# V's two parts and its ones side by side in one row: two matmuls a block for the weighted sums of an fp16 two-part attention, where there were three

## The chip, the cores and the metric

One Trainium2 chip, all 8 cores. Each core computes two of the 16 images, independently of the others. The metric is the device time of the slowest core, in microseconds (us). A core has TensorE (PE), VectorE (DVE), ScalarE (ACT), GpSimd (POOL) and a DMA queue fed by SyncE (SP); matmul results land in eight PSUM banks of 512 fp32 a partition, and GpSimd doesn't read PSUM.

## The reference

Group norm, a 1x1 convolution to q, k and v, attention over the 1024 pixels with 8 heads of 64 channels, a projection, and the residual:

```python
xn = ((xg - mean) * jax.lax.rsqrt(var + EPS)).reshape(b, c, t)      # 32 groups
xn = xn * gn_w[:, None] + gn_b[:, None]
qkv = jnp.einsum('oc,bct->bot', qkv_w, xn) + qkv_b[:, None]          # c = 512, t = 1024
q, k, v = jnp.split(qkv.reshape(b * 8, 3 * 64, t), 3, axis=1)
weight = softmax(jnp.einsum('bct,bcs->bts', q * scale, k * scale))   # fp32
a = jnp.einsum('bts,bcs->bct', weight, v)
hh = jnp.einsum('oc,bct->bot', proj_w, a.reshape(b, c, t)) + proj_b[:, None]
return (xf + hh).reshape(b, c, h, w)
```

## The kernel before, in words

Every fp32 operand of a large product is held as two fp16 numbers, a first part (HI) and a second part (LO, the rest), and a product is three matmuls: HI x HI, HI x LO, LO x HI.

A core first loads and splits weights and image 0 ("the head", up to about 70 us). Then comes one loop of 128 steps, `n` = 0 to 127, 64 for each image. A tile is 128 query pixels of one head. In step `n`, each engine does its own piece, in an order that is written out by hand, and semaphores join them:

- TensorE (`scores`, L559): six 64-row matmuls of 512 columns for the scores of tile n+1 and half of n+2, into five rotating banks SC; every fourth step `outputs_transposed` (L619); `transposes` of tile n-1 (L586, two fp32 128x128 into TO); a portion of a filler (L527: 3 to 6 matmuls of 512 columns of the q, k, v or projection products, bank FB); then `weighted_sum(n-4)` (L609).
- ScalarE: `numerators` (L736: exp of the scores into Pr), `numerators_hi` (L747: PHL), every fourth step `outputs_read` (L760), `transposed_hi` (L753: PTE of tile n-1), and for some steps a filler's first parts or, for image 1, `normalised_hi`.
- VectorE: every fourth step `normalised_outputs`, then `row_max` of tile n+1 (L1068, L1069), `transposed_lo` (L1081: PTE of tile n-1), a finished filler's result (L1057 and others), in eight steps of image 0 between 6 and 34 `normalised` (L1033), and where the next banks wrap around, a first half maximum (L1076).
- GpSimd: the second parts of the numerators (L1234) and of fillers, and the outputs' parts.
- SyncE: for each tile a transposing DMA (PTD<-PHL) that turns six of the eight 128-column blocks of the numerators; the other two blocks go through TensorE (PTE). Besides, loads of residuals and stores.

`weighted_sum(n)` multiplies the eight turned blocks (keys) of tile n, as weights, with V of the head, streamed: the products HI x HI and LO x HI with 65 columns, V's first parts and a column of ones, so that the 65th column becomes the softmax denominator, and HI x LO with 64 columns, V's second parts. All 24 add up in the same 65 columns of bank AV. Four tiles (`k` = 0 to 3) share the bank, each with its 65 columns (`SUMS`). Before the first of four, TensorE waits for `on_done`: VectorE has read the four tiles before. `normalised_outputs(count)` waits for the fourth tile's sums, takes the reciprocal of the four denominators and multiplies. First parts of V (`VH`) lie in rows of 72 elements, second parts (`VL`) in an area of their own.

Of the kernel before, what the change touches and what calls it, by code (L numbers as in the profile page):

```python
# [16 lines left out]
F32 = mybir.dt.float32  # L17
F16 = mybir.dt.float16
U32 = mybir.dt.uint32
ALU = mybir.AluOpType  # L20
ACT = mybir.ActivationFunctionType
AX = mybir.AxisListType

CORES = 8
P = 128
HEADS = 8
GROUPS = 32
EPS = 1e-5
HI, LO = 0, 1
# [10 lines left out]
IMAGES = 2  # L40
# [7 lines left out]
PRODUCTS = ((HI, HI), (HI, LO), (LO, HI))  # L48
# [72 lines left out]
NPHL = 4  # L121
ND = 6
DC = ND * 128
VW = 72
SLOTS = 4
NUMBER = {item: F for F, item in enumerate(FILLERS)}

# [26 lines left out]
def finished(n):  # L154

    if not 0 <= n < IMAGES * STEPS:
        return None
    item, _, hi = portion(n // STEPS, n % STEPS)
    return item if hi == 12 else None
# [24 lines left out]
def wraps(n):  # L184


    first, second = banks_of(n)
    return first > second


def tile_of(b, i):

    pair, u = group_of(b, i // 4)
    return pair, 2 * u + (i % 4) // 2, i % 2


def bass_groupnorm_attention_kernel(nc, x, gn_w, gn_b, qkv_w, qkv_b, proj_w, proj_b, out):
    B, C, HH, WW = x.shape
    T = HH * WW
    D = C // HEADS  # L200
    KC = C // P
    PAIRS = HEADS // 2
    ST = T // P
# [9 lines left out]
    with ExitStack() as ctx:  # L213
        def sb(name, shape, dt):
            return ctx.enter_context(nc.sbuf_tensor(name, shape, dt))

        def sem(name):
            return ctx.enter_context(nc.semaphore(name))
# [3 lines left out]
        Wqkv = sb("Wqkv", [P, 2, KC, 3 * C], F16)  # L222
        Wp = sb("Wp", [P, 2, KC, C], F16)
        XN = sb("XN", [P, 2, 2, KC, T], F16)
        V = sb("V", [P, 2, ST * HEADS * VW + ST * C], F16)
        PTD = sb("PTD", [P, NPT, 2, ND, P], F16)
        PTE = sb("PTE", [P, NPT, 2, ST - ND, P], F16)
        PHL = sb("PHL", [P, NPHL, 2, DC], F16)
# [5 lines left out]
        on = sb("on", [P, 4, D], F32)  # L234
# [1 line left out]
        xres = sb("xres", [P, SLOTS, HALF], F32)  # L236
        id32 = sb("id32", [P, P], F32)
        gavg = sb("gavg", [P, P], F32)
        rinv = sb("rinv", [P, 2, 4], F32)
        nmax = sb("nmax", [P, 4], F32)  # L240
        hmax = sb("hmax", [P, 2], F32)
        nbias = sb("nbias", [P, 4], F32)
# [35 lines left out]
            .rearrange("p (m c) -> p m c", c=C)  # L278
        bq, bp = vecs[:, 0:12], vecs[:, 12:16]
        gwb = vecs[:, 16:24].rearrange("p (k c) -> p k c", k=2)  # L280
        VH = V[:, :, 0:ST * HEADS * VW].rearrange("p b (s h d) -> p b s h d", s=ST, h=HEADS)
        VL = V[:, :, ST * HEADS * VW:].rearrange("p b (s h d) -> p b s h d", s=ST, h=HEADS)
        at_flat = AT[:].rearrange("p a b t -> p (a b t)")
        unused = [at_flat[:, m * C:(m + 1) * C] for m in range(8)]             + [PTE[:].rearrange("p a b c t -> p (a b c t)")[:, m * C:(m + 1) * C] for m in range(4)]
        lent = at_flat[:, 4 * T:8 * T].bitcast(F32).rearrange("p (k t) -> p k t", t=T)
# [8 lines left out]
        AV = ctx.enter_context(nc.psum_tensor("AV", [P, HALF], F32))  # L294
# [3 lines left out]
        TOPS_WIDE = SC[:, 4, P:P + 5]  # L298
        GN_TURNED = FB[:, 0:8]
        BIASES_TURNED = TO[:, 0:16]  # L300
        SUMS = AV[:, 0:4 * (D + 1)].rearrange("p (k d) -> p k d", d=D + 1)
        MEANS = AV[:, HALF - KC:HALF]
        TP = TO[:, 0:(ST - ND) * P].rearrange("p (c t) -> p c t", t=P)
        OT = TO[:, HALF - TG:HALF]
# [40 lines left out]
        turned = [sem(f"turned{c}") for c in range(NPT)]  # L345
        av_tile = sem("av_tile")
        ones_set = sem("ones_set")
        av_done = sem("av_done")
        on_done = sem("on_done")
        ot_done = sem("ot_done")  # L350
        at_read = sem("at_read")
# [5 lines left out]
        dve_chain = sem("dve_chain")  # L357
# [13 lines left out]
        def wait(eng, s, value):  # L371

            if value > 0:
                eng.wait_ge(s, value)
# [117 lines left out]
        def _(pe):  # L492
# [96 lines left out]
            def weighted_sum(n):  # L589

                b, i = n // STEPS, n % STEPS
                pair, _, a = tile_of(b, i)
                h, count, k = 2 * pair + a, n // 4, n % 4
                if i == 0:

                    pe.wait_ge(filler_out, QKV_BEFORE[NUMBER["v", b, 7, 0]] + 1)
                    pe.wait_ge(ones_set, 1)
                if k == 0:

                    wait(pe, on_done, count)  # L600

                pe.wait_ge(tl_done, n + 1)
                pe.wait_ge(turned[n % NPT], 16 * (n // NPT + 1))
                for c in range(ST):
                    for pp, pv in PRODUCTS:
                        cols = D if pv == LO else D + 1
                        v = VL[:, b, c, h] if pv == LO else VH[:, b, c, h, 0:D + 1]
                        pt = PTD[:, n % NPT, pp, c, :] if c < ND else PTE[:, n % NPT, pp, c - ND, :]
                        last = nc.tensor.matmul(SUMS[:, k, 0:cols], pt, v,  # L609
                                                start=(c == 0 and pp == pv), stop=(c == ST - 1 and pp == LO))  # L610
                last.then_inc(av_tile, 1)

            def outputs_transposed(count):

                pe.wait_ge(on_done, count + 1)
                wait(pe, at_read, count)
                wait(pe, tl_done, min(4 * count + 8, IMAGES * STEPS))
                for j in range(2):
                    last = nc.tensor.transpose(OT[:, j * P:(j + 1) * P],  # L619
                                               on[:, 2 * j:2 * j + 2, :].rearrange("p a d -> p (a d)"), id32[:])  # L620
                last.then_inc(ot_done, 1)
# [39 lines left out]
            for b in range(IMAGES):  # L661
                for i in range(STEPS):
                    n = b * STEPS + i
# [23 lines left out]
            last = IMAGES * STEPS  # L687
# [23 lines left out]
        def _(act):  # L711
# [76 lines left out]
            def filler_hi(item):  # L788
# [6 lines left out]
                if kind == "v":  # L795
                    hi = VH[:, b, i0, :, 0:D]
                    y = y.rearrange("p (h d) -> p h d", d=D)
# [41 lines left out]
        def _(dve):  # L839
            v = nc.vector  # L840
            chain = Chain(dve, dve_chain)
# [188 lines left out]
            def normalised(k):  # L1030
                kc, cols = part_of(k)
                dve.wait_ge(xh_done, 2 * KC + k + 1)
                v.scalar_tensor_tensor(xc[:, kc, cols], xc[:, kc, cols], slope[:, kc:kc + 1],  # L1033
                                       shift[:, kc:kc + 1].to_broadcast([P, HALF]), ALU.mult, ALU.add) \
                    .then_inc(xy_done, 1)
# [24 lines left out]
            def row_max(b, i):  # L1060
                dve.wait_ge(s_done, b * STEPS + i + 1)
                n, q = b * STEPS + i, i % 4
                if wraps(n):

                    chain(v.tensor_reduce(hmax[:, 1:2], SC[:, banks_of(n)[1], :], AX.X, ALU.max, negate=True))
                    chain(v.tensor_reduce(nmax[:, q:q + 1], hmax[:], AX.X, ALU.min))
                else:
                    chain(v.tensor_reduce(nmax[:, q:q + 1], scores_of(n)[0][1], AX.X, ALU.max, negate=True))  # L1068
                v.tensor_scalar(nbias[:, q:q + 1], nmax[:, q:q + 1], sscale[:, 0:1], LOG_PS, ALU.mult, ALU.add) \  # L1069
                    .then_inc(nb_done, 1)  # L1070

            def first_half_max(n):


                dve.wait_ge(s_done, n)
                chain.later(v.tensor_reduce(hmax[:, 0:1], SC[:, banks_of(n)[0], :], AX.X, ALU.max, negate=True))  # L1076

            def transposed_lo(n):

                dve.wait_ge(th_done, n + 1)  # L1080
                v.tensor_tensor(PTE[:, n % NPT, LO], TP, PTE[:, n % NPT, HI], ALU.subtract) \  # L1081
                    .then_inc(tl_done, 1)

            def normalised_outputs(count):

                dve.wait_ge(av_tile, 4 * (count + 1))
                chain(v.reciprocal(rinv[:, count % 2, :], SUMS[:, :, D]))
                wait(dve, ot_done, count)
                v.tensor_tensor(on[:], SUMS[:, :, 0:D],  # L1089
                                rinv[:, count % 2, :].unsqueeze(2).to_broadcast([P, 4, D]),  # L1090
                                ALU.mult).then_inc(on_done, 1)

            for kc in range(KC):
# [52 lines left out]
            for b in range(IMAGES):  # L1146
                for i in range(STEPS):
                    n = b * STEPS + i
                    if n % 4 == 0 and n >= 8:
                        normalised_outputs(n // 4 - 2)  # L1150
                    if i + 1 < STEPS:
                        row_max(b, i + 1)
                    elif b == 0:
                        row_max(1, 0)
                    if n >= 1:
                        transposed_lo(n - 1)
                    item = finished(n)
                    if item:
                        filler_scaled(item)
                    if b == 0 and i in Y_STEPS:  # L1160
                        normalised(Y_STEPS.index(i))
                    if n + 2 < IMAGES * STEPS and wraps(n + 2):
                        first_half_max(n + 2)
            normalised_outputs(IMAGES * 16 - 2)
            transposed_lo(IMAGES * STEPS - 1)
            for item in DRAIN_FILLERS:
                filler_scaled(item)
            normalised_outputs(IMAGES * 16 - 1)
            for m, item in enumerate(TAIL_FILLERS):
                filler_scaled(item, TAIL_BANKS[m])  # L1170

        @block.gpsimd
        def _(pool):
# [6 lines left out]
            v.memset(ones[:], 1.0).then_inc(consts, 1)  # L1180
            v.memset(VH[:, :, :, :, D:D + 1], 1.0).then_inc(ones_set, 1)
            chain(v.memset(gavg[:], 1.0 / CPG))
# [34 lines left out]
            def filler_lo(item):  # L1217
# [4 lines left out]
                if kind == "v":  # L1222
                    hi, lo = VH[:, b, i0, :, 0:D], VL[:, b, i0]
                    y = y.rearrange("p (h d) -> p h d", d=D)
# [93 lines left out]
```

## Time and profile before

| | |
|---|---|
| median of 2 runs | 467.36 us (465.18 to 469.54) |
| profiled execution, its own time | 466.71 us |
| its span on the slowest core (core 6) | 464.5 us |
| spans of the 8 cores | 457.1 to 464.5 us |
| busy share of the span, core 6 | PE 93%, DVE 75%, ACT 79%, POOL 71% |
| chain that ended last | PE 71%, ACT 8%, DMA 6%, DVE 6% |
| DMA | 67.94 MB, queue 1 78% of 16 engines |

A share of busy time is over the whole span; the loop's two parts have to be read apart. A matmul's row includes its way through the array, so what it costs in a stream is seen in the distance of starts.

### The profile page before, as it was taken

The numbers are of one execution on the slowest core, as the hardware profiler recorded it, in microseconds if no ns is written. First come the engines' busy times: TensorE is split into PE (matmuls) and PEld (weight loads), VectorE is DVE, ScalarE is ACT, GpSimd is POOL, SyncE is SP. The second block draws the span as 40 slices with busy tenths as digits, with TensorE's granted clock in tenths as the row PEclk, the third lists the DMA queues.
The fourth block names the chain that finished last, engine by engine and source line by source line (L and its number), as shares of the span: only waits on it lengthen the run. The fifth ranks groups of instructions, "written<-read, shape, count | busy, mean of one in ns | idle before, by whom it ended". The sixth has DMA issues, their size and how long they took to land.

```text
span 464.5 us, 12801 instructions; the slowest of 8 cores (457.1 to 464.5 us)
## 1 busy us (share of the span) xinstructions
PE 430.1 (93%) x5011; PEld 252.6 (54%) x5011; DVE 346.3 (75%) x694; ACT 366.6 (79%) x547; POOL 331.0 (71%) x296
## 2 busy tenths in 40 slices
PE   1479997999999999999999999999999999999986
PEld 0324552556556556565656665666566566555643
DVE  4767967888898887777777887877887778777512
ACT  1573447999999899899988999999998888888600
POOL 1162557789998999788777888788778677768721
PEclk9969999999999999999999999999999999999989
DMA  7965002987998797878878887898888899999873
GB/s 209 247 193 167 1 1 48 158 142 134 145 147 151 120 150 132 136 135 142 126 141 123 141 149 133 137 160 138 137 143 133 164 183 187 197 199 219 166 201 113
DMA packets 208774, 67.94 MB, mean 146 GB/s; under 512 B 201536, under 2 KB 201548, under 8 KB 208716
## 3 DMA queue, kind: packets, MB, share of 16 engines
q1 hardware_dynamic: 208656, 67.13, 78.0%
q8 instruction: 40, 0.66, 0.7%
q14 instruction: 18, 0.15, 0.1%
q10 hardware_dynamic: 60, 0.01, 0.0%
HBM read 12.60 MB, written 4.19 MB: 36 GB/s over the span
## 4 chain that ended last, share of the span: by engine, by line
PE 71%; ACT 8%; DMA 6%; DVE 6%; issue 4%; POOL 3%; SPq 1%; DVEq 0%; ACTq 0%
PE FB L527 25%; PE AV L609 16%; PE SC L559 15%; PE TO L586 7%; ACT Pr L736 4%; PE TO L527 3%; DMA xc<-in_x_dram 2%; POOL PHL L1234 2%; PE TO L619 2%; PE SC L527 2%; DMA out_dram<-xres 2%; DMA PTD<-PHL 1%; ACT PTE L753 1%; PE SC L503 1%; DMA xres<-in_x_dram 1%
## 5 line engine op out<-in xcount | busy, mean ns | idle before, releaser
L1234 POOL TENSOR_TENSOR PHL<-Pr,PHL 128x768 f16<-128x768 f32 x128 | 210.6, 1648 | 51.6 <-ACT PHL L747 50.8
L736 ACT ACTIVATE Pr<-SC,nbias,sscale 128x1024 f32<-128x1024 f32 (+1 forms) x154 | 160.2, 1058 | 28.7 <-DVE nbias L1069 23.6
L1068 DVE TENSOR_REDUCE nmax<-SC 128x1 f32<-128x1024 f32 x102 | 124.6, 1222 | 40.9 <-PE SC L559 39.1
L747 ACT ACTIVATE PHL<-Pr 128x768 f16<-128x768 f32 x128 | 107.9, 843 | 4.1
L559 PE MATMUL SC<-QK 64*128 64x512 f16 x768 | 105.6, 379 | 1.2 <-ACT Pr L736 1.2
L609 PEld LDWEIGHTS AV<-V,PTD 128*128 128x128 f16 x2304 | 86.7, 98 | 33.3 <-DVE on L1089 2.5
L609 PE MATMUL AV<-V,PTD 128*128 128x65 f16 (+1 forms) x2304 | 90.6, 193 | 3.0 <-DMA PTD<-PHL 1.8
L527 PE MATMUL FB<-XN,Wqkv 128*128 128x512 f16 x360 | 91.0, 379 | 1.0 <-DVE yf L1057 1.0
L1081 DVE TENSOR_TENSOR PTE<-TO,PTE 128x256 f16<-128x256 f32 x128 | 53.6, 419 | 24.0 <-ACT PTE L753 22.5
L586 PE MATMUL TO<-id,Pr 128*128 128x128 f32 x256 | 53.9, 292 | 4.3 <-DVE PTE L1081 2.9
L586 PEld LDWEIGHTS TO<-id,Pr 128*128 128x128 f32 x256 | 27.2, 141 | 45.6 <-issue 34.5
L753 ACT ACTIVATE PTE<-TO 128x256 f16<-128x256 f32 x128 | 47.2, 369 | 3.1 <-PE TO L586 2.9
L527 PEld LDWEIGHTS FB<-XN,Wqkv 128*128 128x128 f16 x360 | 34.4, 98 | 27.3 <-DVE yf L1057 2.3
L1229 POOL TENSOR_TENSOR QK<-yf,QK 128x512 f16<-128x512 f32 x32 | 40.2, 1256 | 5.8 <-ACT QK L802 5.8
L609 PE MATMUL AV<-V,PTE 128*128 128x65 f16 (+1 forms) x768 | 44.2, 193 | 0.0
L527 PE MATMUL FB<-Wqkv,XN 128*128 128x512 f16 x144 | 37.5, 400 | 5.0 <-DVE Wqkv L962 5.0
L559 PEld LDWEIGHTS SC<-QK 64*128 64x128 f16 x768 | 27.5, 94 | 25.4 <-ACT Pr L736 2.1
L609 PEld LDWEIGHTS AV<-V,PTE 128*128 128x128 f16 x768 | 31.9, 98 | 0.0
L1069 DVE TENSOR_SCALAR nbias<-nmax,sscale 128x1 f32<-128x1 f32 x128 | 27.4, 214 | 4.5
L1229 POOL TENSOR_TENSOR V<-yf,V 128x512 f16<-128x512 f32 x16 | 18.5, 1158 | 15.8 <-ACT V L802 15.8
L1240 POOL TENSOR_SCALAR xres<-xres,vecs 128x512 f32<-128x512 f32 x16 | 11.1, 692 | 26.1 <-DMA xres<-in_x_dram 26.1
L802 ACT ACTIVATE QK<-yf 128x512 f16<-128x512 f32 x32 | 20.0, 624 | 9.6 <-DVE yf L1057 9.6
(133 smaller groups left out, 429.8 us busy)
## 6 DMA issues: line engine op xcount, KB each, us to landing
xc<-in_x_dram SPq DMA_DIRECT2D x8, 512.0 KB, 6.8
xres<-in_x_dram SPq DMA_DIRECT2D x16, 256.0 KB, 4.1
out_dram<-xres SPq DMA_DIRECT2D x16, 256.0 KB, 3.1
QK<-in_L_conv_qkv_w_dram SPq DMA_DIRECT2D x4, 512.0 KB, 14.9
PTD<-PHL SPq DMA_TRANSPOSE x128, 3.8
QK<-in_L_conv_qkv_w_dram SPq DMA_DIRECT2D x4, 256.0 KB, 10.3
PTD<-in_L_conv_proj_w_dram SPq DMA_DIRECT2D x1, 1024.0 KB, 18.7
bias_rows<-in_L_conv_qkv_b_dram ACTq DMA_DIRECT2D x3, 2.0 KB
```

Of the source, the lines that this page charges most:

```text
L527: ins = nc.tensor.matmul(bank, lhsT, rhs, start=(n == 0), stop=(n == 11))
L559: yield nc.tensor.matmul(SC[:, bank, :], QK[rows, slot, 0, pq, t * P:(t + 1) * P], QK[rows, slot, 1, pk, half * HALF:(half + 1) * HALF], s ...
L586: last = nc.tensor.transpose(TP[:, c - ND, :], Pr[:, n % 2, c * P:(c + 1) * P], id32[:])
L609: last = nc.tensor.matmul(SUMS[:, k, 0:cols], pt, v, start=(c == 0 and pp == pv), stop=(c == ST - 1 and pp == LO))
L736: ins = nc.scalar.activation(Pr[:, n % 2, cols], banks, ACT.Exp, bias=nbias[:, n % 4:n % 4 + 1], scale=sscale[:, 0:1])
L747: nc.scalar.activation(PHL[:, n % NPHL, HI], Pr[:, n % 2, 0:DC], ACT.Copy).then_inc(ph_done, 1)
L753: nc.scalar.activation(PTE[:, n % NPT, HI], TP, ACT.Copy).then_inc(th_done, 1)
L1068: chain(v.tensor_reduce(nmax[:, q:q + 1], scores_of(n)[0][1], AX.X, ALU.max, negate=True))
L1069: v.tensor_scalar(nbias[:, q:q + 1], nmax[:, q:q + 1], sscale[:, 0:1], LOG_PS, ALU.mult, ALU.add) \
L1081: v.tensor_tensor(PTE[:, n % NPT, LO], TP, PTE[:, n % NPT, HI], ALU.subtract) \
L1229: v.tensor_tensor(lo, y, hi, ALU.subtract).then_inc(filler_out, 1)
L1234: v.tensor_tensor(PHL[:, n % NPHL, LO], Pr[:, n % 2, 0:DC], PHL[:, n % NPHL, HI], ALU.subtract).then_inc(pl_done, 1)
```

## The change

V's parts now lie in one row of 136 elements for each head and key block: 64 second parts, 64 first parts, one 1. A matmul with the numerators' first parts as weights streams all 129 columns, which gives the products HI x LO and HI x HI and the denominators side by side; one with the numerators' second parts streams the last 65. A tile's result so has 129 columns, and two tiles share bank AV in place of four. VectorE adds the halves (`tensor_reduce` over the pair) into a new SBUF buffer `both`, signals `av_read`, and multiplies `both` by the reciprocals. The block of VectorE runs for every pair of tiles, at steps n = 6, 8, 10, ...

```diff
-VW = 72
+VW = 136
...
-        V = sb("V", [P, 2, ST * HEADS * VW + ST * C], F16)
+        V = sb("V", [P, 2, ST * HEADS * VW], F16)
...
-        rinv = sb("rinv", [P, 2, 4], F32)
+        rinv = sb("rinv", [P, 2, 2], F32)
+        both = sb("both", [P, 2, D], F32)
...
-        VH = V[:, :, 0:ST * HEADS * VW].rearrange("p b (s h d) -> p b s h d", s=ST, h=HEADS)
-        VL = V[:, :, ST * HEADS * VW:].rearrange("p b (s h d) -> p b s h d", s=ST, h=HEADS)
+        V_ROWS = V[:].rearrange("p b (s h d) -> p b s h d", s=ST, h=HEADS)
+        VL, VH = V_ROWS[:, :, :, :, 0:D], V_ROWS[:, :, :, :, D:2 * D + 1]
...
-        SUMS = AV[:, 0:4 * (D + 1)].rearrange("p (k d) -> p k d", d=D + 1)
+        SUMS = AV[:, 0:2 * (2 * D + 1)].rearrange("p (k d) -> p k d", d=2 * D + 1)
...
-                h, count, k = 2 * pair + a, n // 4, n % 4
+                h, count, k = 2 * pair + a, n // 2, n % 2
...
-                    wait(pe, on_done, count)
+                    wait(pe, av_read, count)
...
                 for c in range(ST):
-                    for pp, pv in PRODUCTS:
-                        cols = D if pv == LO else D + 1
-                        v = VL[:, b, c, h] if pv == LO else VH[:, b, c, h, 0:D + 1]
+                    for pp in (HI, LO) if c == 0 else (LO, HI):
+                        first = 0 if pp == HI else D
                         pt = PTD[:, n % NPT, pp, c, :] if c < ND else PTE[:, n % NPT, pp, c - ND, :]
-                        last = nc.tensor.matmul(SUMS[:, k, 0:cols], pt, v,
-                                                start=(c == 0 and pp == pv), stop=(c == ST - 1 and pp == LO))
+                        last = nc.tensor.matmul(SUMS[:, k, first:2 * D + 1], pt, V_ROWS[:, b, c, h, first:2 * D + 1],
+                                                start=(c == 0 and pp == HI), stop=(c == ST - 1 and pp == HI))
...
-                pe.wait_ge(on_done, count + 1)
+                pe.wait_ge(on_done, 2 * (count + 1))
...
-            def normalised_outputs(count):
-
-                dve.wait_ge(av_tile, 4 * (count + 1))
-                chain(v.reciprocal(rinv[:, count % 2, :], SUMS[:, :, D]))
-                wait(dve, ot_done, count)
-                v.tensor_tensor(on[:], SUMS[:, :, 0:D],
-                                rinv[:, count % 2, :].unsqueeze(2).to_broadcast([P, 4, D]),
+            def normalised_outputs(pair):
+
+                dve.wait_ge(av_tile, 2 * (pair + 1))
+                wait(dve, on_done, pair)
+                chain.later(v.reciprocal(rinv[:, pair % 2, :], SUMS[:, :, 2 * D]))
+                v.tensor_reduce(both[:], SUMS[:, :, 0:2 * D].rearrange("p k (l d) -> p k d l", l=2), AX.X, ALU.add) \
+                    .then_inc(av_read, 1)
+                dve.wait_ge(dve_chain, chain.n)
+                dve.wait_ge(av_read, pair + 1)
+                wait(dve, ot_done, pair // 2)
+                v.tensor_tensor(on[:, 2 * (pair % 2):2 * (pair % 2) + 2, :], both[:],
+                                rinv[:, pair % 2, :].unsqueeze(2).to_broadcast([P, 2, D]),
                                 ALU.mult).then_inc(on_done, 1)
...
-                    if n % 4 == 0 and n >= 8:
-                        normalised_outputs(n // 4 - 2)
+                    if n % 2 == 0 and n >= 6:
+                        normalised_outputs(n // 2 - 3)
...
-            normalised_outputs(IMAGES * 16 - 2)
+            normalised_outputs(IMAGES * 32 - 3)
             transposed_lo(IMAGES * STEPS - 1)
+            normalised_outputs(IMAGES * 32 - 2)
             for item in DRAIN_FILLERS:
                 filler_scaled(item)
-            normalised_outputs(IMAGES * 16 - 1)
+            normalised_outputs(IMAGES * 32 - 1)
```

On TensorE, the sums of tile 14 in step 18, before. PTD and PTE are the turned numerators, `turned4` is the transposing DMA's semaphore:

```order
L609 MATMUL AV<-V,PTD 128x65 [waits turned4,tl_done]
L609 MATMUL AV<-V,PTD 128x64
L609 MATMUL AV<-V,PTD 128x65 x2
L609 MATMUL AV<-V,PTD 128x64
L609 MATMUL AV<-V,PTD 128x65 x2
```

And the same place now:

```order
L609 MATMUL AV<-V,PTD 128x129 [waits turned4,tl_done,av_read]
L609 MATMUL AV<-V,PTD 128x65 x2
L609 MATMUL AV<-V,PTD 128x129
L609 MATMUL AV<-V,PTD 128x65
L609 MATMUL AV<-V,PTD 128x129
```

Tile 14 begins a pair, so its sums now also wait for `av_read`; before, tiles 12 to 15 shared one wait, at tile 12. A tile has 8 matmuls of 129 columns and 8 of 65.

On VectorE, steps 18 and 19 of image 0 and the start of step 20, before. L1087 and L1089 are the block of `normalised_outputs`, L1068 and L1069 the row maximum, L1081 the second parts of the blocks turned by TensorE:

```order
L1068 TENSOR_REDUCE nmax<-SC 128x1 [waits s_done]
L1069 TENSOR_SCALAR nbias<-nmax,sscale 128x1 [waits dve_chain]
L1081 TENSOR_TENSOR PTE<-TO,PTE 128x256 [waits th_done]
L1068 TENSOR_REDUCE nmax<-SC 128x1 [waits s_done]
L1069 TENSOR_SCALAR nbias<-nmax,sscale 128x1 [waits dve_chain]
L1081 TENSOR_TENSOR PTE<-TO,PTE 128x256 [waits th_done]
L1087 RECIPROCAL rinv<-AV 128x4 [waits av_tile]
L1089 TENSOR_TENSOR on<-AV,rinv 128x256 [waits ot_done,dve_chain]
L1068 TENSOR_REDUCE nmax<-SC 128x1 [waits s_done]
```

The same place now:

```order
L1088 RECIPROCAL rinv<-AV 128x2 [waits on_done,av_tile]
L1089 TENSOR_REDUCE both<-AV 128x128
L1094 TENSOR_TENSOR on<-both,rinv 128x128 [waits ot_done,av_read,dve_chain]
L1068 TENSOR_REDUCE nmax<-SC 128x1 [waits s_done]
L1069 TENSOR_SCALAR nbias<-nmax,sscale 128x1 [waits dve_chain]
L1081 TENSOR_TENSOR PTE<-TO,PTE 128x256 [waits th_done]
L1068 TENSOR_REDUCE nmax<-SC 128x1 [waits s_done]
L1069 TENSOR_SCALAR nbias<-nmax,sscale 128x1 [waits dve_chain]
L1081 TENSOR_TENSOR PTE<-TO,PTE 128x256 [waits th_done]
L1088 RECIPROCAL rinv<-AV 128x2 [waits on_done,av_tile]
L1089 TENSOR_REDUCE both<-AV 128x128
L1094 TENSOR_TENSOR on<-both,rinv 128x128 [waits ot_done,av_read,dve_chain]
```

A block of three instructions stands ahead of the row maximum in step 18 too, where none stood, and one of three in place of two in step 20.

## Rows read from the trace of the kernel before

**Rows 1.** Span and granted clock, core 3 and core 6, the profiled one.
```profile
core 3: 459.8 us, clock 1.000
...
core 6: 464.5 us, clock 0.985
```

**Rows 2.** Stretches of the loop, core 6: length, PE, PEld, DVE, ACT, POOL busy (instructions), clock, DMA share, GB/s.
```profile
90.00:150.00 60.00, 57.86 (x785) 35.01 (x783) 51.45 (x97) 58.13 (x88) 54.43 (x43) 1.00 0.84 143
165.00:370.00 205.00, 205.00 (x2641) 123.80 (x2639) 160.04 (x305) 186.93 (x271) 165.86 (x135) 1.00 0.85 140
370.00:415.00 45.00, 45.00 (x590) 27.24 (x586) 34.29 (x66) 38.33 (x55) 31.43 (x29) 1.00 1.00 196
```

**Rows 3.** Two of these stretches, the score matmuls (L559) alone.
```profile
90.00:150.00 60.00, 17.58 (x130) 4.65 (x132) 1.00 0.84 143
165.00:370.00 205.00, 58.50 (x428) 15.10 (x430) 1.00 0.85 140
```

**Rows 4.** Timeline of PE, the step at 286 us: start, length in us.
```profile
286.26 0.70 PE L609 MATMUL AV<-V,PTD 128*128 128x65 f16 x18
286.80 0.34 PE L609 MATMUL AV<-V,PTE 128*128 128x65 f16 x6
287.07 0.82 PE L559 MATMUL SC<-QK 64*128 64x512 f16 x6
287.83 0.44 PE L586 MATMUL TO<-id,Pr 128*128 128x128 f32 x2
288.10 1.03 PE L527 MATMUL FB<-XN,Wqkv 128*128 128x512 f16 x4
288.96 0.71 PE L609 MATMUL AV<-V,PTD 128*128 128x65 f16 x18
```

**Rows 5.** Groups by line: busy us, mean ns, idle before.
```profile
L1068 DVE TENSOR_REDUCE nmax<-SC 128x1 f32<-128x1024 f32 x102 | 124.6, 1222 | 40.9 <-PE SC L559 39.1
...
L609 PEld LDWEIGHTS AV<-V,PTD 128*128 128x128 f16 x2304 | 86.7, 98 | 33.3 <-DVE on L1089 2.5 <-issue 2.0
...
L1076 DVE TENSOR_REDUCE hmax<-SC 128x1 f32<-128x512 f32 x26 | 17.7, 681 | 0.0
...
L1089 DVE TENSOR_TENSOR on<-AV,rinv 128x256 f32<-128x256 f32 x32 | 13.6, 425 | 1.1
...
L1087 DVE RECIPROCAL rinv<-AV 128x4 f32<-128x4 f32 x32 | 5.7, 178 | 2.8 <-PE AV L609 2.5
...
L953 DVE TENSOR_REDUCE row_sum<-PTD 128x4 f32<-128x2048 f32 x1 | 2.3, 2276 | 0.0
```

**Rows 6.** Timeline of DVE: a step, a late block, an early block.
```profile
287.94 1.23 DVE L1068 TENSOR_REDUCE nmax<-SC 128x1 f32<-128x1024 f32 x1 [0.90 <-PE SC L559]
...
290.98 0.17 DVE L1087 RECIPROCAL rinv<-AV 128x4 f32<-128x4 f32 x1
291.18 0.42 DVE L1089 TENSOR_TENSOR on<-AV,rinv 128x256 f32<-128x256 f32 x1
...
300.95 0.18 DVE L1087 RECIPROCAL rinv<-AV 128x4 f32<-128x4 f32 x1 [0.15 <-PE AV L609]
301.17 0.42 DVE L1089 TENSOR_TENSOR on<-AV,rinv 128x256 f32<-128x256 f32 x1
```

**Rows 7.** Waits, 84 to 166 us, then 165 to 395 us: total us, times, longest.
```profile
DVE PTE L1081 <- ACT PTE L753: 8.4, 14, 1.2
...
ACT Pr L736 <- DVE nbias L1069: 2.3, 5, 1.2
...
DVE nmax L1068 <- PE SC L559: 1.3, 5, 0.4
...
DVE nmax L1068 <- PE SC L559: 32.6, 47, 1.6
```

**Rows 8.** Timeline of PE after the loop.
```profile
439.94 0.72 PE L609 MATMUL AV<-V,PTD 128*128 128x65 f16 x18 [1.16 <-DVE on L1089]
...
444.30 0.70 PE L609 MATMUL AV<-V,PTD 128*128 128x65 f16 x18 [1.77 <-DMA PTD<-PHL]
```

More of the change, by code:

```diff
@@ L347, in bass_groupnorm_attention_kernel @@
         ones_set = sem("ones_set")
-        av_done = sem("av_done")
+        av_read = sem("av_read")
         on_done = sem("on_done")
```

## Prediction

> **What bounds the kernel now.** I read the list of cores first. The profiled core is the slowest, 464.5 us of span at clock 0.985, and the execution took 466.71 us, so 2.2 us lie around the span [rows 1]. That execution is 0.65 us below the median of the two runs shown, 467.36; the sum below is made against 466.7.
>
> The table by stretches comes next [rows 2]. From 165 to 415 us TensorE's column is as long as the stretch, 205.00 of 205.00 and 45.00 of 45.00. In the same stretches VectorE is busy 78% and 76% and ScalarE 91% and 85%. From 90 to 150 us it is different: TensorE 57.86 of 60, ScalarE 58.13 of 60 (97%), VectorE 51.45 (86%). So there are two regimes, and the border is near the place where image 1's normalisation work on VectorE and ScalarE ends (step 34). To turn stretches into steps, I count score matmuls, six to a step [rows 3]: 428 / 6 = 71.3 steps in 205 us, 2.87 us a step, and 130 / 6 = 21.7 steps in 60 us, 2.77 us a step. VectorE therefore works 160.04 / 71.3 = 2.24 us a step late and 51.45 / 21.7 = 2.37 us a step early.
>
> A full busy column doesn't say how fast TensorE's own work could go, since a matmul's row includes its drain. So I take starts. In the step at 286 us [rows 4] the weighted sums start at 286.26, their last six matmuls at 286.80, the scores at 287.07, the transposes at 287.83, the filler at 288.10 and the next weighted sums at 288.96. Each piece follows the one before, 2.70 us in all for a step with four filler matmuls. In this regime what TensorE saves is time saved, as long as nobody else becomes late.
>
> Last, the table of waits tells who has room [rows 7]. From 165 to 395 us VectorE stood 32.6 us, 47 times, waiting for TensorE's scores, so it was ahead. From 84 to 166 us it stood only 1.3 us for scores, and 8.4 us for ScalarE's transposed first parts. There VectorE is never early for the row maximum, and ScalarE, at 97%, waits for its bias.
>
> **TensorE's part of the change.** Per tile, 24 matmuls of 65, 64 and 65 columns become 16 of 129 and 65. The columns are the same, 8 x 194 = 1552. Only what a matmul costs beyond its columns can be saved, eight times a tile. From [rows 4]: 18 matmuls lie between 286.26 and 286.80, 0.030 us each with their weight loads; the whole 24 cost 0.72 us of streaming (the further 0.1 us to the scores' start is the change to 64-row weights and stays). Four 512-column matmuls lie between 288.10 and 288.96, 0.215 us each. A line through (65, 0.030) and (512, 0.215) has 0.41 ns a column and gives 0.057 us for 129 columns. A tile then costs 8 x (0.057 + 0.030) = 0.69 us, which is **0.03 us less** than 0.72. If columns alone counted, at 0.215 / 512 = 0.42 ns, a tile would cost 0.65 us and the gain be 0.07. On the other side, if the load of 128x128 weights, 98 ns [rows 5], stood in full beside a 129-column matmul, a tile would cost 8 x (0.098 + 0.030) = 1.02 us, 0.30 more. I take the line, since both its ends are f16 matmuls with a load of their own, and 65 columns at 0.030 us show that loads are hidden behind even shorter streams. In the 92 steps from 36 on, where TensorE sets the pace, that is -2.8 us; with a little from before I put **-3 us** (-9 to 0).
>
> The Trainium skill, page "TensorE: Matmul & The Clock Gate", section "Back-to-back issue gap", states for streams of weight load and matmul about 81 ns a matmul at 128 columns. By that figure a tile would cost 8 x (0.081 + 0.030) = 0.89 us, 0.17 us more than now, 22 us over the 128 tiles, and the change would be a loss. The 0.030 us at 65 columns [rows 4] speaks against a floor of that size, but no row here has 128 f16 columns, so it is named again below.
>
> **VectorE's part.** Before, 32 blocks: a reciprocal of 0.178 us and a multiplication of 128x256 of 0.425 us [rows 5], 0.60 us each, 19.3 us. After, 64 blocks. The reciprocal of two columns is 0.17 us. The new reduction reads 256 elements a partition: the reductions over 1024 and 512 take 1.222 and 0.681 us [rows 5], a line with 1.06 ns an element above 0.14, so 0.41 us for 256. The multiplication halves its elements: 0.16 + 0.13 = 0.29 us. Together 0.87 us, plus the gap before the multiplication: in [rows 6] the reciprocal at 300.95 takes 0.18 and the multiplication starts at 301.17, so 0.04 us. That makes 0.9 us a block, 58 us, and **38 us more VectorE work in all, 0.30 us a step**. For the reduction, whose input is read in pairs 64 elements apart, no row stands; it is bounded by 0.27 (the elements alone) and by twice the 0.41.
>
> What hides it? Late: 2.24 + 0.30 = 2.54 us of 2.87, 88%. A block starts when the weighted sums of the step before end, and the row maximum that stands behind it in VectorE's queue waits for scores that end 0.8 us after that, so most of the 0.9 us fills a wait that is there anyway (0.90 us at 287.94 in [rows 6]); 0.1 us hangs over, every second step. That delays ScalarE's exponentials, not TensorE, which needs them a step later. Early: 2.37 + 0.30 = 2.67 us of 2.77, 96%, before any gap, in steps 6 to 35. There 15 blocks of 0.9 take the place of 7 of 0.6, 9.3 us more over some 83 us, against 14% idle (12 us) that is mostly waiting for ScalarE's part of the same step. The wait is in the loop: the reduction stands ahead of the row maximum, that ahead of the bias, that ahead of an exponential on an engine with 3% to spare. So the cost is between 0 and 9 us; I take the middle, **+4.5 us**.
>
> **The hand-off.** The weighted sums now wait for VectorE every second tile, not every fourth. Queued behind this wait on TensorE are the next scores and everything after them. VectorE has from the end of one tile's sums to the start of the next, 0.82 + 0.27 + 0.86 = 1.9 us. It needs 0.17 + 0.41 for reciprocal and reduction, a bit less than the 0.60 before, since the multiplication now reads SBUF and no longer holds the bank. In the worst step shown [rows 6] VectorE comes from a filler's result and half a maximum, begins at 290.98 and gives the bank back at 291.60, just before the sums at 291.68. Such steps now fall on blocks twice as often, and VectorE arrives later in them. 43 hand-offs instead of 21 in steps 36 to 121, some six of these of the late kind, at 0 to 0.6 us: **+1 us** (0 to 4).
>
> **The rest.** The V parts are written 136 elements apart in place of 72 (first) and 64 (second): the same element counts on ScalarE and GpSimd, 16 results; nothing. At the end one more stop stands between the sums of tiles 125 and 126. The stop that exists there already cost 1.16 us, but the new one lies in front of the 1.77 us in which TensorE waits for a transposing DMA anyway [rows 8]: 0, at most 1.
>
> **Sum.** 466.7 - 3 + 4.5 + 1 = 469.2 us. That is +0.4% against the median; a measurement of this kernel tells no change from about 2%, 9.3 us (458.0 to 476.7).
>
> **Rivals.**
> (A) VectorE becomes the engine that sets the pace. Mechanism: the pairwise reduction takes twice what its elements say, 0.82 us, so a block takes 1.3 us and VectorE 2.24 + 0.65 - 0.15 = 2.74 us a step, against 2.70 for a step with four filler matmuls; early 2.87 against 2.77. Price: early steps 30 x 0.25 = 7.5 plus their waits (4.5 more), late some 60 short steps x 0.07 = 4, less 3, with hand-offs of 2: 466.7 + 15 = 482 us. It decides from a block of about 1.2 us on. For it: 96% early. Against: a reduction of 2048 elements into four results took 2.276 us [rows 5], 1.1 ns an element as with one result, so the line should hold. 0.11.
> (B) Columns alone count on TensorE and VectorE's work is hidden everywhere: 466.7 - 0.068 x 128 = 458.0 us. For it: 32.6 us of VectorE's waits are for TensorE. Against: those are late, and 65 columns cost 0.030 and not 0.027. 0.05.
> (C) Weight loads surface beside the wider matmuls: +0.30 x 128 = 38, 505 us, by the load of 98 ns. For it: loads and matmuls now alternate in a new rhythm. Against: 0.030 us for a load and a short matmul together. By the page's figure it would be 489. 0.03.
> That the change does less than it says is no case: the order shows 2048 matmuls in place of 3072, of the same columns.
>
> **How the numbers follow.** Forecast 0.81, A 0.11, B 0.05, C 0.03. The forecast's bounds are 466.7 - 3.5 = 463 with nothing lost, and 466.7 - 3 + 9 + 4 + 1 = 478 with all of it. This range leaves out A, B and C, just under 2 in 10. Slower by over 2%: A, C and the forecast's upper end, 0.15. Faster by over 2%: half of B, 0.03. Within: 0.82.
>
> **What would show it.** Starts of the weighted sums: 0.057 us after a 129-column matmul, 0.030 after 65, a tile 0.69. A reduction row of 0.41 us and a multiplication of 0.29. Steps from 36 on 0.03 us shorter. The early stretch longer, with VectorE above 95%. The prediction is wrong if the 129-column matmuls start 0.08 or more apart, if the reduction takes over 0.6, if VectorE's block makes TensorE wait in more than a few late steps, or if the early stretch doesn't change.

## The result, and the profile after

The changed kernel is **slower by 4.2%**: 485.94 us median of 11 runs against 466.44 of 10 runs of the kernel before, a ratio of 1.042 (95% interval 1.038 to 1.045). The forecast was 469.2 us, 463 to 478. The profiled execution took 488.25 us, with a span of 486.1 us on core 6 and the granted clock at 0.996 over the span, so the clock is not the cause. Some executions of these kernels run at a lower granted clock on one die or both and take some per cent longer; the medians and ratios here leave them out.

The stretches again, of the kernel after; the columns are those of [rows 2].

```profile
90.00:150.00 60.00, 50.13 (x516) 27.98 (x512) 53.36 (x102) 49.54 (x74) 47.06 (x37) 1.00 0.75 125
165.00:370.00 205.00, 197.93 (x1992) 114.62 (x1989) 177.69 (x363) 179.43 (x265) 162.63 (x131) 1.00 0.81 133
370.00:415.00 45.00, 44.41 (x444) 25.76 (x443) 38.46 (x83) 37.88 (x56) 32.11 (x29) 1.00 0.92 170
```

And the score matmuls alone in two of them, to be read beside [rows 3]:

```profile
90.00:150.00 60.00, 15.61 (x114) 4.01 (x114) 1.00 0.75 125
165.00:370.00 205.00, 56.67 (x414) 14.56 (x414) 1.00 0.81 133
```

114 / 6 = 19.0 steps in 60 us, 3.16 us a step, where it was 2.77. 414 / 6 = 69.0 steps in 205 us, 2.97 where it was 2.87. Early, every engine is less busy than before except VectorE, yet VectorE is not full either: 53.36 of 60. So the engines wait for each other. The starts of the scores place the loss (medians of the eight cores of each profiled execution; up to step 36 the cores of a kernel agree within 0.2 us; the lines from the third on belong to experiments told below):

| kernel | start of loop to step 36 | step 36 to step 120 |
|---|---|---|
| before | 104.0 us | 241.0 us |
| after | 115.1 us | 248.4 us |
| psum_both | 109.3 us | 239.4 us |
| no_add | 104.7 us | 238.7 us |
| add_unread | 109.3 us | 239.4 us |
| old_mm_two_tiles | 104.8 us | 241.0 us |
| before_plus_one_input | 105.0 us | 241.1 us |
| before_plus_two_inputs | 112.5 us | 246.1 us |
| mul_after_max | 110.4 us | 256.8 us |
| wide_from_36 | 104.2 us | 239.5 us |

11 us are lost early and 7 late; a few more go behind step 120 (49.5 us before and 53.7 after on core 6), where the cores of one kernel already differ by up to 7 us. The groups of VectorE's block, to be read beside [rows 5] (busy us, mean ns, idle before):

```profile
L1094 DVE TENSOR_TENSOR on<-both,rinv 128x128 f32<-128x128 f32 x64 | 39.2, 612 | 6.4 <-issue 0.4 <-PE TO L619 0.3
...
L1089 DVE TENSOR_REDUCE both<-AV 128x128 f32<-128x256 f32 x64 | 25.8, 404 | 0.0
...
L1088 DVE RECIPROCAL rinv<-AV 128x2 f32<-128x2 f32 x64 | 10.3, 161 | 1.2 <-PE AV L609 0.8
```

The reciprocal and the reduction cost what the sum has, 0.16 and 0.40 us. The multiplication costs 612 ns in place of 290. Its answer by line gives shortest, median and longest in ns:

```profile
L1094 DVE TENSOR_TENSOR on<-both,rinv x64: 291/429/1765, 89.5 to 468.9; 128x128 f32<-128x128 f32 x64
```

The same 128 elements take 291 ns at best and 1765 at worst, while the reduction beside it takes 398 to 406 ns in all 64 cases. What sets the length can be read off the trace, case by case. In 36 of the 64 cases an instruction of GpSimd that had begun earlier had more than 0.16 us left to run, and every one of these multiplications ended 0.13 to 0.15 us after GpSimd's end. The other 28 took 291 to 294 ns. The timeline of the kernel after around one long case, all engines (start, length in us):

```profile
303.16 0.16 DVE L1088 RECIPROCAL rinv<-AV 128x2 f32<-128x2 f32 x1
303.23 0.40 DVE L1089 TENSOR_REDUCE both<-AV 128x128 f32<-128x256 f32 x1
...
303.69 1.66 POOL L1240 TENSOR_TENSOR PHL<-Pr,PHL 128x768 f16<-128x768 f32 x1 [0.33 <-ACT PHL L747]
303.73 1.76 DVE L1094 TENSOR_TENSOR on<-both,rinv 128x128 f32<-128x128 f32 x1
303.74 0.69 PE L609 MATMUL AV<-V,PTD 128*128 128x129 f16 x12
...
304.27 0.33 PE L609 MATMUL AV<-V,PTE 128*128 128x65 f16 x4
304.53 0.82 PE L560 MATMUL SC<-QK 64*128 64x512 f16 x6
...
305.42 0.68 DVE L1065 TENSOR_REDUCE hmax<-SC 128x1 f32<-128x512 f32 x1
306.13 0.15 DVE L1066 TENSOR_REDUCE nmax<-hmax 128x1 f32<-128x2 f32 x1
306.32 0.21 DVE L1069 TENSOR_SCALAR nbias<-nmax,sscale 128x1 f32<-128x1 f32 x1
...
306.57 1.45 ACT L736 ACTIVATE Pr<-SC,nbias,sscale 128x512 f32<-128x512 f32 x2 [2.16 <-DVE nbias L1069]
...
307.01 0.41 PE L619 MATMUL TO<-id,on 128*128 128x128 f32 x2 [1.65 <-DVE PTE L1081]
```

GpSimd begins its 128x768 subtraction at 303.69, and the multiplication begins 0.04 us later. It ends at 305.49, just past GpSimd's end at 305.35: 0.15 us after GpSimd, like the others. Behind it stand the row maximum and the bias. ScalarE waits 2.16 us for the bias, and TensorE 1.65 us for VectorE. The multiplications of [rows 6] read PSUM and one SBUF tensor, and took 424 to 426 ns in all 32 cases. Now both inputs, `both` and the broadcast `rinv`, lie in SBUF.

In TensorE's part, the sums' matmuls start at 303.74, 304.27 and the scores at 304.53: 0.79 us, where [rows 4] have 0.81. Twelve matmuls in 0.53 us are 0.044 each, the mean of 129 and 65 columns; the line of the forecast gives (0.057 + 0.030) / 2 = 0.044. One by one, from 200 to 400 us, the next matmul starts 0.056 us (median) after one of 129 columns and 0.029 us after one of 65.

### The profile page after: what moved, and what is told of

Its sections match the earlier page's. It is cut to its first block and busy times, and to the rows that moved or that the text cites. A ratio compares the mean times of both kernels' runs of the same rounds, so it can differ in the third digit from the quotient of the medians.

```text
span 486.1 us, 10977 instructions; the slowest of 8 cores (478.2 to 486.1 us)
## 1 busy us (share of the span) xinstructions
PE 432.6 (89%) x3987; PEld 245.1 (50%) x3987; DVE 390.2 (80%) x822; ACT 364.5 (75%) x547; POOL 331.7 (68%) x296
## 5 line engine op out<-in xcount | busy, mean ns | idle before, releaser
L736 ACT ACTIVATE Pr<-SC,nbias,sscale 128x1024 f32<-128x1024 f32 (+1 forms) x154 | 160.3, 1059 | 52.6 <-DVE nbias L1069 49.5
L1068 DVE TENSOR_REDUCE nmax<-SC 128x1 f32<-128x1024 f32 x102 | 124.1, 1217 | 8.3 <-PE SC L560 7.9
L609 PEld LDWEIGHTS AV<-V,PTD 128*128 128x128 f16 x1536 | 80.2, 97 | 36.1 <-DVE both L1089 7.0
L609 PE MATMUL AV<-V,PTD 128*128 128x129 f16 (+1 forms) x1536 | 88.1, 206 | 4.6 <-DVE both L1089 3.2
L1081 DVE TENSOR_TENSOR PTE<-TO,PTE 128x256 f16<-128x256 f32 x128 | 53.8, 420 | 36.2 <-ACT PTE L753 35.6
L1094 DVE TENSOR_TENSOR on<-both,rinv 128x128 f32<-128x128 f32 x64 | 39.2, 612 | 6.4 <-issue 0.4
L609 PE MATMUL AV<-V,PTE 128*128 128x65 f16 (+1 forms) x512 | 43.2, 206 | 0.0
L1069 DVE TENSOR_SCALAR nbias<-nmax,sscale 128x1 f32<-128x1 f32 x128 | 27.4, 214 | 4.5
```

The lines of the kernel that those rows point to most:

```text
L609: last = nc.tensor.matmul(SUMS[:, k, first:2 * D + 1], pt, V_ROWS[:, b, c, h, first:2 * D + 1], start=(c == 0 and pp == HI), stop=(c == ST ...
L736: ins = nc.scalar.activation(Pr[:, n % 2, cols], banks, ACT.Exp, bias=nbias[:, n % 4:n % 4 + 1], scale=sscale[:, 0:1])
L1094: v.tensor_tensor(on[:, 2 * (pair % 2):2 * (pair % 2) + 2, :], both[:], rinv[:, pair % 2, :].unsqueeze(2).to_broadcast([P, 2, D]), ALU.mul ...
```

## The experiments

Ratios are to runs of the kernel before on the same chip; its median was 464.80 us beside the first four kernels, 465.85 beside the next four and 465.67 beside the last two. In numbers 1 to 3, and in 10 from tile 36 on, TensorE gets the bank back after the multiplication (`on_done`) and not after the reduction.

**1. The added halves in PSUM** (`psum_both`). The reduction writes to spare columns of bank AV, so the multiplication again has one input in PSUM:

```diff
-        both = sb("both", [P, 2, D], F32)
+        both = AV[:, 320:320 + 2 * D].rearrange("p (k d) -> p k d", d=D)
...
-                    wait(pe, av_read, count)
+                    wait(pe, on_done, count)
```

> The changed kernel with one edit: the added halves are written to spare columns of bank AV in place of SBUF, so the multiplication reads PSUM and one SBUF operand; the bank is given back after the multiplication, not after the reduction. Theory 1 (the multiplication with two SBUF operands stands still while GpSimd works): its row falls from a mean of 612 ns with a largest of 1765 to 290 ns throughout, VectorE loses 20 us of work, and the time is 469 to 475 us. Theory 2 (what costs is a block every second step ahead of the row maximum and twice the hand-offs): the time stays at 483 us or more, since the bank is even held 0.3 us longer.

Measured: 469.42 us, ratio 1.008 (1.005 to 1.012). The instructions that use AV on VectorE (shortest, median, longest in ns):

```profile
L1088 DVE RECIPROCAL rinv<-AV x64: 156/160/173, 88.9 to 452.7; 128x2 f32<-128x2 f32 x64
L1089 DVE TENSOR_REDUCE AV<-AV x64: 405/412/414, 89.0 to 452.8; 128x128 f32<-128x256 f32 x64
L1092 DVE TENSOR_TENSOR on<-AV,rinv x64: 291/292/293, 89.4 to 453.2; 128x128 f32<-128x128 f32 x64
```

The multiplication is 292 ns in every case, and about 15 of the 19.5 us are gone, though the bank is held longer. Theory 2 has fallen. What is left is 0.8%: by the table above 5.3 us lost before step 36, 1.6 us gained after it.

**2. No addition** (`no_add`): the multiplication reads the first parts' half of the sums, the reduction is gone.

```diff
-                v.tensor_reduce(both[:], SUMS[:, :, 0:2 * D].rearrange("p k (l d) -> p k d l", l=2), AX.X, ALU.add) \
-                    .then_inc(av_read, 1)
...
-                v.tensor_tensor(on[:, 2 * (pair % 2):2 * (pair % 2) + 2, :], both[:],
+                v.tensor_tensor(on[:, 2 * (pair % 2):2 * (pair % 2) + 2, :], SUMS[:, :, D:2 * D],
```

> The changed kernel without the reduction: the multiplication reads only the first parts' half of the sums from PSUM, so V's second parts are left out of the result. Matmuls, two tiles a bank and a block every second step stay. Theory 1: 465 to 468 us, since the block is 0.16 + 0.29 = 0.45 us, and TensorE's 0.03 us a tile are gained. Theory 2: over 475 us, since block count, place and hand-offs are unchanged.

Measured: 463.14 us, 0.997 (0.993 to 1.001), a little under the 465 to 468 that were expected. Even when VectorE's addition costs nothing, the gain is not clear of the noise. The table by stretches is sharper: 0.7 us lost early, 2.3 us gained in the 84 steps from 36 to 120.

**3. An addition that nobody reads** (`add_unread`): number 2 with the reduction back, into SBUF.

```diff
-                v.tensor_reduce(both[:], SUMS[:, :, 0:2 * D]...) .then_inc(av_read, 1)
+                chain.later(v.tensor_reduce(both[:], SUMS[:, :, 0:2 * D]...))
```

> As the kernel without the reduction, but the reduction runs and nobody reads its result (the output leaves out V's second parts again); the multiplication still reads PSUM. It prices the 0.40 us of the reduction alone, 64 times. Theory 1: 468 to 473 us. Theory 2: 480 us or more.

Measured: 470.44 us, 1.012 (1.004 to 1.019), as `psum_both`. 64 reductions, 25.8 us of VectorE, cost 6 to 7 us of time. Against number 2, 4.6 us of it fall up to step 36, for 15 reductions (6 us of VectorE), and only 0.7 us from there to step 120, for 42 of them (17 us). The reduction also keeps the bank 0.4 us longer, and which of the two costs the 4.6 us is not told apart. Where the result is written (SBUF here, PSUM there) makes no difference that shows.

**4. The old matmuls, two tiles to a bank** (`old_mm_two_tiles`): 24 matmuls a tile, block of reciprocal and multiplication from PSUM every second step.

```diff
-        SUMS = AV[:, 0:4 * (D + 1)].rearrange("p (k d) -> p k d", d=D + 1)
+        SUMS = AV[:, 0:2 * (D + 1)].rearrange("p (k d) -> p k d", d=D + 1)
...
-                    if n % 4 == 0 and n >= 8:
-                        normalised_outputs(n // 4 - 2)
+                    if n % 2 == 0 and n >= 6:
+                        normalised_outputs(n // 2 - 3)
```

> The kernel before with its 24 matmuls a tile, but two tiles to a bank and a block (reciprocal of 2, multiplication of 128x128 from PSUM) every second step, placed as in the changed kernel. It prices the hand-offs and the doubled block alone. Theory 1: 467 to 469 us. Theory 2: 474 us or more.

Measured: 465.55 us, 1.002 (0.999 to 1.006), under the 467 to 469 that were expected. Twice the hand-offs cost nothing that the time tells; by the table 0.8 us early and nothing late.

**5 and 6. The stand-still by itself, in the kernel before.** One unread instruction is added at the head of every second step: with two SBUF inputs (`before_plus_two_inputs`, `+` line 1), or with one (`before_plus_one_input`, `+` line 2).

```diff
+                        chain.later(v.tensor_tensor(spare[:], ones[:], gavg[:], ALU.mult))
...
+                        chain.later(v.tensor_reduce(spare[:, 0:2], gavg[:].rearrange("p (k d) -> p k d", d=D), AX.X, ALU.add))
```

> The kernel before, with one multiplication of 128x128 fp32 added at the start of every second step from step 6 on; both inputs and the output lie in SBUF and nobody reads the result. Port theory (a VectorE instruction with two SBUF inputs stands still while GpSimd works): its mean is 0.5 us or more with a largest near 1.7, and the kernel becomes 10 to 20 us slower. Rival (only the number of elements counts, as a row ahead of the row maximum): 0.29 us each, and 466 to 469 us.

> The kernel before, with a reduction of 128x128 fp32 of SBUF into two numbers added at the same places, unread: about the same length, but one SBUF input. Port theory: its length hardly varies (0.25 to 0.3 us) and the time is 466 to 468 us. Rival: the same time as its twin with two inputs.

Measured: 479.75 us, 1.026 (1.018 to 1.034), and 467.07 us, 1.002 (0.998 to 1.005). The added instruction in the one and in the other:

```profile
L1153 DVE TENSOR_TENSOR spare<-ones,gavg x61: 280/518/1493, 88.1 to 448.3; 128x128 f32<-128x128 f32 x61
```

```profile
L1153 DVE TENSOR_REDUCE spare<-gavg x61: 273/276/278, 88.7 to 435.4; 128x2 f32<-128x128 f32 x61
```

Same place, same number, nearly the same shortest length. With one SBUF input it varies by 5 ns and is free; with two it is held to a mean of 662 ns and costs 2.6%. The two also differ in what they write, 128 numbers against 2, but that is not it: the multiplication of number 1 writes 128 to SBUF, with one of its inputs in PSUM, and keeps to 291 to 293 ns. So the cause shows without anything else of the change.

**7 and 8. The reciprocal as a number a partition** (`scalar_mul`), and the same behind the row maximum (`scalar_mul_after_max`). Only one tensor input, but all in SBUF:

```diff
+                for k in range(2):
+                    ins = v.tensor_scalar(on[:, 2 * (pair % 2) + k, :], both[:, k, :], rinv[:, pair % 2, k:k + 1], None, ALU.mult)
```

> The changed kernel, with the multiplication replaced by two of 128x64, each with the reciprocal as a number a partition, so that only the added halves are an SBUF tensor input; the bank is still given back after the reduction. Port theory, if one tensor input never stands still: each takes 0.15 to 0.25 us, and the time is 468 to 472 us. If such a form takes both of VectorE's ports, its largest row is again above 1 us and the time stays above 478 us. Theory of the doubled hand-offs was set aside by the runs so far (a doubled block with the old matmuls cost 0.2%).

> As the kernel with two multiplications of 128x64, but they stand behind the row maximum and its bias; ahead of it only the reciprocal and the reduction are left (0.16 + 0.40 us). If in the early steps it is the work ahead of the row maximum that costs, their loss shrinks from 5 us to 2 or less and the time is 463 to 467 us. If VectorE's total is what counts, it is 468 us or more. If the form stands still while GpSimd works, its rows tell, and the time lies above 472 us.

Measured: 519.47 us (two runs), 1.114 (1.105 to 1.122), and 515.45 us, 1.104 (1.096 to 1.112). Neither cured anything; the other branch of each expectation, that this form stands still too, came about. The profiled run of number 7 had a granted clock of 0.980, so a small part of its time may be the clock's.

```profile
L1095 DVE TENSOR_SCALAR on<-both,rinv x128: 241/256/1725, 88.8 to 502.3; 128x64 f32<-128x64 f32 x128
```

Twice as many instructions, each of which may be held up: a mean of 633 ns, 75.7 us in all. All 40 that began with more than 0.16 us of a GpSimd instruction left ended 0.05 us after it. In number 8 the same form has a median of 857 ns and a longest of 1674. "One tensor input" is thus not the condition; the reduction of number 6 is free, this form is not.

**9. The multiplication behind the row maximum** (`mul_after_max`).

```diff
+                    if n % 2 == 0 and n >= 6:
+                        multiplied_outputs(n // 2 - 3)
                     if n >= 1:
                         transposed_lo(n - 1)
```

> The changed kernel with its one multiplication of two SBUF inputs, but behind the row maximum and its bias; reciprocal and reduction stay ahead and the bank is given back at the same point. It asks whether the place of the stand-still matters. If the harm comes through the row maximum and the exponentials that wait for it, most of the 16 us beyond the version without the stand-still (469.6 us) go: 470 to 476 us. If VectorE's time is what counts wherever it is lost, 482 to 487 us.

Measured: 487.69 us, 1.046 (1.041 to 1.050). No better. But the row and the table show that neither expectation was the whole of it:

```profile
L1097 DVE TENSOR_TENSOR on<-both,rinv x64: 280/1076/1740, 91.5 to 468.5; 128x128 f32<-128x128 f32 x64
```

At this place it meets GpSimd far more often: a median of 1076 ns, 64.1 us in all against 39.2 us ahead of the maximum. 25 us more stand-still for the same time: lost time behind the row maximum costs less per us, but there is more of it. The stretches tell how much less, against `psum_both`, where nothing stands still. Up to step 36, 6.3 us of stand-still ahead of the row maximum cost 5.8 us, and 9.3 us behind it only 1.1. From step 36 to 120, some 12 us ahead of it cost 9.0, and some 36 us behind it 17.4. So early the harm comes through the row maximum, as the first expectation says; late, three times the stand-still costs twice the time.

**10. The new matmuls only where TensorE sets the pace** (`wide_from_36`): tiles 0 to 35 as before, from tile 36 on as in `psum_both`.

```diff
+                wide = n >= FIRST_WIDE
+                if not wide:
+                    count, k = 2 * (n // 4), n % 4
...
+                    if n % 4 == 0 and 8 <= n <= FIRST_WIDE + 4:
+                        four_outputs(n // 4 - 2)
-                    if n % 2 == 0 and n >= 6:
+                    if n % 2 == 0 and n >= FIRST_WIDE + 6:
```

> Tiles 0 to 35 with the old 24 matmuls, four to a bank and the old block; from tile 36 on the 16 matmuls, two to a bank, with the added halves in PSUM. It keeps the old code where VectorE and ScalarE are full, and the new one where TensorE sets the pace. From the step times of the version with the halves in PSUM (5.2 us lost up to step 36, 1.7 us gained after it) I expect a ratio of 0.995 to 0.998 to the kernel before, 463.5 to 465.5 us; if the early loss moves to the later steps, 1.000 or more.

Measured: 462.87 us, 0.995 (0.991 to 0.999). Its stretches:

```profile
90.00:150.00 60.00, 57.44 (x761) 34.40 (x760) 51.85 (x97) 57.98 (x86) 54.12 (x42) 1.00 0.83 143
165.00:370.00 205.00, 204.90 (x2135) 120.78 (x2136) 173.70 (x369) 187.35 (x274) 166.95 (x137) 1.00 0.83 139
```

Early it is the kernel before, 57.44 against 57.86 [rows 2]. Late, VectorE carries 173.70 us where it carried 160.04, and TensorE still fills its column. It is 0.5% faster than the kernel before, at the edge of the 0.995 to 0.998 that the step times of number 1 had given; a difference this small only just clears its interval.

## Why the prediction was wrong

**What bounds the kernel**: right. Late, TensorE's savings arrive (241.0 to 239.4 us in `psum_both`); early, added VectorE work costs time (104.0 to 109.3). But the sign named for the early stretch, VectorE above 95%, did not come: 53.36 of 60 us in the changed kernel, 89%, and 53.07 in `psum_both`. What costs early is the wait in the loop, which the prediction named, and not a VectorE that is full.

**TensorE's part**: right in mechanism and size, the columns stay and only the surplus of eight matmuls goes. In `no_add`, where VectorE adds least, 84 late steps take 2.3 us less, 0.027 us a tile, where the sum has 0.03. The figure of 81 ns at 128 columns, which the prediction took from the Trainium skill, page "TensorE: Matmul & The Clock Gate", section "Back-to-back issue gap", as the ground for 489 us, is not what this trace shows: 0.056 us at 129 columns. The measured time lies near those 489 us by accident.

**VectorE's part: here the prediction failed**, in the sentence "The multiplication halves its elements: 0.16 + 0.13 = 0.29 us". The row behind it [rows 5] is a multiplication with one input in PSUM. The new one has both in SBUF. The trace of the kernel before had a row for just this, which I passed over: `normalised` reads `xc` and the broadcast `shift`, both in SBUF, while GpSimd works, and a filler's result of the same 512 elements reads one input from PSUM. Whoever looks at GpSimd beside it finds the rule in the kernel before already: all 8 of these `normalised` began while a GpSimd instruction ran, and each ended 0.55 us after it. Shortest, median and longest in ns, in the kernel before:

```profile
L1033 DVE SCALAR_TENSOR_TENSOR xc<-xc,slope,shift x8: 789/1259/1623, 91.0 to 171.2; 128x512 f32<-128x512 f32 x8
```

```profile
L1045 DVE SCALAR_TENSOR_TENSOR xres<-FB,result_scale,xres x12: 741/741/751, 360.5 to 449.5; 128x512 f32<-128x512 f32 x12
```

One varies by 834 ns, the other by 10, though 8 of the 16 residual results (four go to another bank, with the same lengths) also began while GpSimd worked. Held up by the 0.5 us that separate their medians, the new block would have been priced at 1.4 us instead of 0.9, above the point at which rival A decides. The 0.29 us is the shortest case; the mean was 0.612, 64 x 0.32 = 21 us more VectorE work than in the sum, nearly all ahead of a row maximum. The bounds missed it too: the reduction was bounded from both sides, the multiplication was not. In the hand-off, "since the multiplication now reads SBUF and no longer holds the bank" names the very fact that does the damage, and counts it as a gain.

A rule for this stands in the Trainium skill, page "SBUF — State Buffer", section "Who interferes with whom": "A DVE instruction with two SBUF inputs contends with a GpSimd instruction that reads SBUF". The trace agrees: 280 to 1493 ns with two inputs beside 273 to 278 with one (numbers 5 and 6). By the same section of the Trainium skill a form with one tensor that uses both of VectorE's port pairs contends as well; the 241 to 1725 ns of number 7 agree with it, and so does the rest that is left when GpSimd ends: 0.147 us for 128 elements and 0.548 for 512 in the forms with two tensors, but 0.05 for 64 in this one, where their rate would give 0.08. The prediction weighed a page of the Trainium skill on what matmuls cost, and none on what VectorE's new instruction shares with GpSimd.

**The other terms**, read from the runs in which nothing stands still. `psum_both` is nearly the change without the stand-still (only the bank comes back later): 469.42 us, where the sum has 469.2; against the kernel before on the same chip it is +0.8%, where 469.2 / 466.7 is +0.5%. Early VectorE work: the reduction costs 4.6 us up to step 36 (number 3 against number 2), where I put +4.5. That was the middle of a range from 0 to 9, so the size is luck.

**The hand-off**: +1 us was about right in size, not in place. By number 4 twice the hand-offs cost 0.8 us up to step 36 and nothing in the late steps for which it was put down.

**The rivals**: A gave 482 us and said that the point lies at a block of about 1.2 us. The block became 0.16 + 0.40 + 0.61, 1.2 us with the gap. So the price was near, and the mechanism was another: A doubled the reduction, which stayed at 0.404 us, and VectorE didn't become full (178 of 205 us late). The price was near by luck as well: it counts 0.25 us an early step where its own rates, 2.87 against 2.77, give 0.10, and 0.07 us a late one where 2.74 against 2.70 give 0.04. B and C didn't occur.

Not settled: how the 15 us divide between delayed exponentials and lost VectorE time (number 9 changed the place and with it the amount), and which property of the form in number 7 makes it stand still, since only this one size was run.

## What to carry to other kernels

When an edit moves an operand of a VectorE instruction from PSUM to SBUF, price it anew and look at what GpSimd does at that time: the same 128 elements cost 0.29 us beside a PSUM operand, and 0.6 us on average, up to 1.8, beside a GpSimd that is two thirds busy. How long one stands still can be read off a trace: until GpSimd's instruction ends. Read shortest, median and longest of a group, not the mean alone: a wide spread for one shape is a stand-still, and the trace before the change may hold one already; a price taken from a row holds only for the same places of the operands. And if a change gains on one engine and costs on another, apply it only to the steps in which the first sets the pace.

## What the runs showed of the hardware

- With two inputs in SBUF a VectorE instruction that begins in the midst of one of GpSimd's ends a fixed time after it: 0.13 to 0.15 us for 128 elements, 0.55 us for 512.
- It works the other way round too. GpSimd's 128x768 subtraction keeps a median of 1644 ns before and 1645 after, but where it began during one of the long `normalised` instructions of the kernel before, it took 2.09 us in place of 1.64, and seven 128x512 subtractions took 1.60 to 1.62 in place of 1.16. Where it begins during the short multiplication of the changed kernel it loses 0.06 us at most:

```profile
104.63 1.08 DVE L1033 SCALAR_TENSOR_TENSOR xc<-xc,slope,shift 128x512 f32<-128x512 f32 x1
105.12 2.09 POOL L1234 TENSOR_TENSOR PHL<-Pr,PHL 128x768 f16<-128x768 f32 x1
```

- Weight load and matmul together cost little beyond the columns, at 129 as at 65: 0.044 us a matmul of 97 columns on average, where the columns at 0.42 ns are 0.041.
- A reduction over pairs 64 elements apart in PSUM runs at the same rate as one over neighbours: 0.404 us for 256 elements, by the line of [rows 5] 0.41.
